# One score product per tile and a new order of transposes, scan, taps and GpSimd's work in the main loop of a decoder layer

**Profile.** How to read it: one execution, slowest core, us unless ns; L and a number is a source line. 1 busy time by engine, 2 the same in 40 slices (tenths; PEclk the granted TensorE clock), 3 DMA queues, 4 the chain that set the end, 5 groups by cost and what they waited for, 6 DMA issues and landing times. The chain is left out here.

```text
span 1085.4 us, 16766 instructions
## 1 busy us (share of the span) xinstructions
PE 985.3 (91%) x4716; PEld 738.6 (68%) x4716; DVE 894.0 (82%) x1333; ACT 586.2 (54%) x1177; POOL 358.8 (33%) x276
## 2 busy tenths in 40 slices
PE   4999789989998999999999899999999669979996
PEld 3666567767776777777777677677777424368885
DVE  6678599989998998999899899799989658873335
ACT  5554476656675675676567566566656223322221
POOL 0110123434443342443344344343334223422222
PEclk8999899999999999999999999899999869989998
DMA  8114144443543543535335344344433040010001
GB/s 304 38 46 132 51 137 155 143 148 117 162 129 116 159 132 116 174 118 168 122 118 173 116 140 151 116 137 154 141 123 108 13 109 1 0 35 1 1 1 39
DMA packets 95695, 117.89 MB, mean 109 GB/s; under 512 B 7892, under 2 KB 73980, under 8 KB 95118
## 3 DMA queue, kind: packets, MB, share of 16 engines
q1 hardware_dynamic: 95630, 117.20, 34.6%
HBM read 115.74 MB, written 1.44 MB: 108 GB/s over the span
## 5 line engine op out<-in xcount | busy, mean ns | idle before, releaser
L44 PE MATMUL bank<-x_hi,m_w_hi 128*128 128x512 f32 x512 | 214.4, 419 | 6.7 <-DVE m_w_lo L838 3.5
L44 PE MATMUL bank<-x_hi,m_w_lo 128*128 128x512 f32 x512 | 207.1, 405 | 0.0
L44 PE MATMUL bank<-x_lo,m_w_hi 128*128 128x512 f32 x512 | 206.7, 404 | 0.0
L985 POOL TENSOR_SCALAR_AFFINE_SELECT csb<-csb 128x1024 f32<-128x1024 f32 x64 | 78.9, 1233 | 331.0 <-POOLq L982 322.8
L847 DVE TENSOR_TENSOR m_sc<-m_ex,cb 128x384 f32<-128x384 f32 x256 | 174.3, 681 | 1.3 <-ACT m_ex L779 1.3
L582 DVE SCALAR_TENSOR_TENSOR m_v<-bank,conv_w,m_v 128x510 f32<-128x510 f32 (+2 forms) x192 | 141.8, 739 | 10.0 <-ACT m_v L819 2.7
L777 ACT ACTIVATE m_ex<-csb,ncs_tok 128x256 f32<-128x256 f32 x256 | 127.1, 496 | 5.0 <-issue 3.4
L968 POOL TENSOR_TENSOR m_o_lo<-m_raw_o,m_o_hi 128x512 fp32r<-128x512 f32 x64 | 116.7, 1824 | 26.5 <-ACT m_o_hi L811 26.3
L44 PEld LDWEIGHTS bank<-x_hi,m_w_hi 128*128 128x128 f32 x512 | 98.7, 193 | 38.9 <-issue 12.5
L697 PE MATMUL bank<-m_sc,m_x_tok 128*64 128x256 f32 (+1 forms) x1024 | 98.4, 334 | 20.8 <-DVE m_x_tok L855 20.3
L44 PEld LDWEIGHTS bank<-x_hi,m_w_lo 128*128 128x128 f32 x512 | 99.0, 193 | 23.9
(11 more groups left out here) (196 smaller groups left out, 1789.7 us busy)
## 6 DMA issues: line engine op xcount, KB each, us to landing
raw_main<-in_w_main SPq DMA_DIRECT2D x64, 512.0 KB, 3.4
csb<-cs_rows SPq DMA_DIRECT2D x64, 512.0 KB, 4.9
csb<-cs_rows SPq DMA_DIRECT2D x64, 256.0 KB, 5.4
m_raw_o<-in_w_out SPq DMA_DIRECT2D x64, 256.0 KB, 3.7
raw<-in_w_side SPq DMA_DIRECT2D x17, 256.0 KB, 2.7
feat<-in_ctx_tok SPq DMA_DIRECT2D x1, 1536.0 KB, 12.0
xt<-in_xt SPq DMA_DIRECT2D x4, 256.0 KB, 4.2
wk<-in_wk_t SPq DMA_DIRECT2D x1, 1024.0 KB, 6.8
```

Source lines behind the costliest of these rows:

```text
L44: ins = nc.tensor.matmul(out, w, x, start=first and n == 0, stop=last and n == len(pairs) - 1, skip_group_check=extra)
L985: nc.gpsimd.affine_select(out=diag, in_=diag, pattern=[[0, 8], [1, P]], base=0, channel_multiplier=-1, compare_op=ALU.is_ge, fill=masked). ...
```

**Starting point.**

| | before |
|---|---|
| median of 3 runs | 1088.81 us (1086.27 to 1089.35) |
| profiled execution | 1087.23 us, its span 1085.4 us |
| PE busy | 985.3 us (91%) |
| VectorE (DVE) busy | 894.0 us (82%) |
| ScalarE (ACT) busy | 586.2 us (54%) |
| GpSimd (POOL) busy | 358.8 us (33%) |
| mean granted clock of TensorE | 0.957 of full |

**Task.**

```python
proj = hidden_states @ in_proj_w.T                 # x: [2, 256, 512]
gate, xBC, dt = jnp.split(proj, [INTER, INTER + CONV_DIM], axis=-1)   # INTER = 128 heads * 64
conv = depthwise_conv(xBC, conv_w, taps=4) + conv_b
xBC = jax.nn.silu(conv)
x, Bm, Cm = jnp.split(xBC, [INTER, INTER + NG * SS], axis=-1)         # NG = 8 groups, SS = 128
...
Lmat = jnp.where(tri, jnp.exp(seg), 0.0)           # seg = cs[l] - cs[s], per head
scores = (C @ B.T) * Lmat                          # per head; C @ B.T is one per group
Y = scores @ (x * dt) + x * D
yg = Y * jax.nn.silu(gate)
rstd = jax.lax.rsqrt(jnp.mean(jnp.square(yg), over the 1024 columns of a group) + EPS)
return (yg * rstd * norm_w) @ out_proj_w.T
```

**Patch.** A step now begins with one score product for the whole tile (four before, spread over the step), then silu, then the taking of tokens, which was at its end; the taps stand together at its end. TensorE does gate, transposes, scan, x and the whole output projection in this order. ScalarE makes the exponentials of tile p within step p, and no longer one step later, so the rows are loaded and masked a step earlier. GpSimd waits for the score product before its sum of squares (now one step later) and the mask, and for `y_lo` before `o_lo`. The additions at a group's close are spread in another way.

```diff
@@ sync: the order of loads
             for j in range(2, 8):
+                if j >= 3:
+                    load_rows(0, j - 1)
                 load_w(0, j)
                 if j >= 4:
                     load_o(0, j - 3)
-                    load_rows(0, j - 2)
             with sp.Fori(1, GROUPS) as g:
                 for j in range(8):
+                    load_rows(*lag(g, j, 1))
                     load_w(g, j)
                     load_o(*lag(g, j, 3))
-                    load_rows(*lag(g, j, 2))
+            load_rows(GROUPS - 1, 7)
...
@@ tensor: scan and step
-                reach(pe, S["sc"], 4 * n + 4)
+                reach(pe, S["sc"], n + 1)
...
                     project(bank_gate, 0, j % 2).then_inc(S["gate_mm"], 1)
-                if U:
-                    scan(*lag(g, j, 2))
-                if A:
-
-                    reach(pe, S["x_silu"], p)
-                    project(bank_x, 1, j % 2).then_inc(S["x_mm"], 1)
-                if O:
-                    out_project(og, oj, (0, 1))
                 if T:
                     reach(pe, S["x_silu"], p)
                     reach(pe, S["x_tok"], p - 1)
...
                     ins.then_inc(S["tr"], 1)
+                if U:
+                    scan(*lag(g, j, 2))
+                if A:
+
+                    reach(pe, S["x_silu"], p)
+                    project(bank_x, 1, j % 2).then_inc(S["x_mm"], 1)
                 if O:
-                    out_project(og, oj, (2, 3))
+                    out_project(og, oj, range(TT))
...
@@ scalar: exps and step
                 if u == 0:
                     reach(act, S["mask"], n + 1)
-                reach(act, S["sc"], 4 * n + u - 3)
+                    reach(act, S["sc"], n)
...
                 if T:
-                    exps(*lag(g, j, 1), 0)
                     tanh_x(*lag(g, j, 1))
-                    exps(*lag(g, j, 1), 1)
-                if A:
-                    reach(act, S["gate_mm"], p + 1)
-
-                    reach(act, S["gate_s"], p - 1)
-                    nc.scalar.activation(gate_th[:, j % 2, :], bank_gate[:], ACT.Tanh, scale=0.5)\
-                        .then_inc(S["gate_th"], 1)
-                if T:
-                    exps(*lag(g, j, 1), 2)
-                    exps(*lag(g, j, 1), 3)
                 if U:
...
                     nc.scalar.activation(o_hi[:, uj % 2, :], raw_o[:, uj % 2, :], ACT.Copy).then_inc(S["o_hi"], 1)
+                if A:
+                    exps(g, j, 0)
+                    reach(act, S["gate_mm"], p + 1)
+
+                    reach(act, S["gate_s"], p - 1)
+                    nc.scalar.activation(gate_th[:, j % 2, :], bank_gate[:], ACT.Tanh, scale=0.5)\
+                        .then_inc(S["gate_th"], 1)
+                    for u in range(1, 4):
+                        exps(g, j, u)
+                if U:
                     reach(act, S["y_g"], n + 1)
...
@@ vector: scores and step
-            def scores(g, j, u):
+            def scores(g, j):
 
                 n = 8 * g + j
-                reach(dve, S["ex"], 4 * n + u + 1)
-                if u == 0:
-                    reach(dve, S["y_mm"], n - 1)
-                nc.vector.tensor_tensor(sc[:, j % 2, u, :], ex[:, u, :],
-                                        cb[:, bass.ds(g, 1), u % 2, :].rearrange("p a n -> p (a n)"), ALU.mult)\
+                reach(dve, S["ex"], 4 * n + 4)
+                reach(dve, S["y_mm"], n - 1)
+                both = cb[:, bass.ds(g, 1), :, :].broadcast_to([P, 2, BATCH, BLK])
+                nc.vector.tensor_tensor(sc[:, j % 2, :, :].rearrange("p (h b) n -> p h b n", h=2),
+                                        ex[:].rearrange("p (h b) n -> p h b n", h=2), both, ALU.mult)\
                     .then_inc(S["sc"], 1)
...
                 if T:
-                    scores(*lag(g, j, 1), 0)
+                    scores(*lag(g, j, 1))
                     silu(p - 1, lag(g, j, 1)[1])
-                    scores(*lag(g, j, 1), 1)
+                    take_tokens(p - 1, lag(g, j, 1)[1])
                 if A:
                     reach(dve, S["gate_th"], p + 1)
...
-                if closing:
-                    add_group(og, (0, 1))
                 if U:
...
                 if closing:
-                    add_group(og, (2, 3))
-                if T:
-                    scores(*lag(g, j, 1), 2)
+                    add_group(og, (0,))
                 if U:
                     reach(dve, S["y_a"], n + 1)
...
                         .then_inc(S["y_g"], 1)
+                if closing:
+                    add_group(og, (1,))
                 if A and not (isinstance(g, int) and g == GROUPS - 1 and j == 7):
                     halve(*((g, j + 1) if j < 7 else (g + 1, 0)))
+                if closing:
+                    add_group(og, (2, 3))
                 if U:
...
                     reach(dve, S["v0"], p + 1)
                     tap(1)
-                if T:
-                    scores(*lag(g, j, 1), 3)
-                if A:
                     reach(dve, S["conv"], 3 * p + 1)
                     tap(2)
                     reach(dve, S["conv"], 3 * p + 2)
                     tap(3)
-                if T:
-                    take_tokens(p - 1, lag(g, j, 1)[1])
...
@@ gpsimd: step
             def step(g, j, A, T, U, O):
+                p = 8 * g + j
                 og, oj = lag(g, j, 4)
-                if A:
-                    hide_future(g, j)
                 if oj == 7 and not (isinstance(og, int) and og < 0):
                     root(og)
+                if T:
+
+                    reach(pool, S["sc"], p)
+                if O:
+                    add_squares(*lag(g, j, 3))
+                if A and not (isinstance(g, int) and g == GROUPS - 1 and j == 7):
+                    hide_future(*((g, j + 1) if j < 7 else (g + 1, 0)))
                 if U:
                     ug, uj = lag(g, j, 2)
                     n = 8 * ug + uj
+
+                    reach(pool, S["y_lo"], n + 1)
                     reach(pool, ld_o[uj % 2], 16 * (4 * ug + uj // 2 + 1))
                     reach(pool, S["o_hi"], n + 1)
                     nc.gpsimd.tensor_tensor(o_lo[:, uj % 2, :], raw_o[:, uj % 2, :],
                                             o_hi[:, uj % 2, :].bitcast(F32), ALU.subtract).then_inc(S["o_lo"], 1)
-                    reach(pool, S["y_sq"], n + 1)
-                    if uj == 1:
-
-                        reach(pool, S["ss_mm"], ug)
-                        nc.gpsimd.tensor_tensor(sqa[:], sq[:, 0, :], sq[:, 1, :], ALU.add).then_inc(S["sq_sum"], 2)
-                    elif uj >= 2:
-                        reach(pool, S["sq_sum"], n)
-                        nc.gpsimd.tensor_tensor(sqa[:], sqa[:], sq[:, uj % 2, :], ALU.add).then_inc(S["sq_sum"], 1)
+
+            def add_squares(g, j):
+                n = 8 * g + j
+                reach(pool, S["y_sq"], n + 1)
+                if j == 1:
+
+                    reach(pool, S["ss_mm"], g)
+                    nc.gpsimd.tensor_tensor(sqa[:], sq[:, 0, :], sq[:, 1, :], ALU.add).then_inc(S["sq_sum"], 2)
+                elif j >= 2:
+                    reach(pool, S["sq_sum"], n)
+                    nc.gpsimd.tensor_tensor(sqa[:], sqa[:], sq[:, j % 2, :], ALU.add).then_inc(S["sq_sum"], 1)
...
             nc.gpsimd.memset(rstd[:], 0.0).then_inc(S["rstd"], 1)
+            hide_future(0, 0)
             steps(pool, step)
```

More of the change, by code:

```diff
@@ L667, in _ @@
                     load_o(0, j - 3)
-                    load_rows(0, j - 2)
             with sp.Fori(1, GROUPS) as g:
                 for j in range(8):
+                    load_rows(*lag(g, j, 1))
                     load_w(g, j)
                     load_o(*lag(g, j, 3))
-                    load_rows(*lag(g, j, 2))
+            load_rows(GROUPS - 1, 7)
             for j in range(3):
                 load_o(*lag(GROUPS, j, 3))
-                if j < 2:
-                    load_rows(*lag(GROUPS, j, 2))
         @block.tensor
```

**Predicted.** VectorE was taken to bind the main loop, then TensorE or a loop of waits; 14 us from ordinary steps and 7 from closings sum to 21 saved, giving 1067 us, range 1053 to 1083.

**After the run.** The kernel now needs 2.8% more time.

| | before | after |
|---|---|---|
| median | 1087.54 us (1082.93 to 1089.35, 4 runs) | 1118.84 us (1115.57 to 1120.84, 4 runs) |
| ratio to before | | 1.0285 (95% interval 1.0245 to 1.0325) |
| span of the profiled execution | 1085.4 us | 1117.8 us |
| VectorE busy | 894.0 us | 814.5 us |
| from the first gate product to the last (63 steps) | 705.9 us | 735.8 us |

A forecast was written before the change was run, and what follows sets the result against it.

The forecast's parts named there:

- the ordinary step: Main loop: steps fall from 10.7 to about 10.45 us, 56 times 0.25, a gain of 14 us.
- The chain itself: Loop of waits in a step, x's end through v0, taps, scores, silu, transposes, scan and x: 10.45 us.
- VectorE was read rightly: Main loop: freed of GpSimd's overlap, VectorE needs some 8.8 us of an 11.20 us step and no longer binds.
- The closing of a group: Closing step falls from 14.65 to 13.6 us by losing its wait for m_x_tok: 7 us over seven groups.
- TensorE would run slowly behind it again: At a group's close, TensorE may again run its next matmuls at 0.43 us instead of 0.23.
- The way to the other side: y_lo or last exponentials end after v0: steps 0.5 us over the sum, closings stay 14.65, kernel about 1103 us; slower 0.06.

**Why the prediction was wrong.**

The forecast was 1067 us, faster by 21; measured were 1118.84 us, 2.85% slower than before.

- **What the loss was.** ScalarE fetched its own code again at every back edge of the rolled loop (groups 1 to 6 as one body of eight steps), and the chain that sets the step had to wait for it. Queue 14 had 29 packets of 8192 bytes in 500 us, and two of them start between the branch and the next instruction at each of five back edges. As an estimate from 265 instructions and 128 to a packet, the body lay in four such pieces, and after the shifts, which took the fetches away, in three. From the branch to the next instruction went 5.2 to 7.0 us, to the tanh of x 7.5 to 9.2 us, and the tanh stands on the chain taps, tanh, silu, transposes, scan, x. TensorE stood still for up to 5.7 us and ran part of the next step at the lower clock: 0.87 of full over 12.8 us. Four do-nothing instructions at ScalarE's start took the changed kernel from 1118.8 to 1089.8 us, 64 of them to 1091.7 us; writing out ScalarE's loop alone gave 1083.4 us. That is 27 to 29 us of the 31 lost. This is shown; the count of pieces is an estimate. The kernel before fetches as many packets, 29, yet the same 64 instructions gave it nothing (1086.0 against 1086.4 us): its stall was 2.4 to 2.6 us long and hidden. By the same records a stall as short as that would have been hidden in the new order as well (an estimate: the first work at 2.9 us behind the branch, needed at 3.3), so it is the place of the loop in the code, and with it the length of the stall, that made the loss, more than the tanh standing first. No run changed the first instruction alone.
- **The step of the forecast that failed first** was the rule that the length of a step is the sum of the instructions on its chain, at the rates read from the middle of a group. It held no term for the back edge. The trace of the kernel before did have the signs: ScalarE idle with nothing to wait for that the profile shows ("issue") in five places, 0.4 to 0.9 us each, four of them right behind the back edge, and a queue of instruction packets. To ask what stands behind the back edge in the new order would have raised the doubt, though not its size, 27 to 29 us.
- **The second step that failed** was the ordinary step, forecast to fall from 10.7 to 10.45 us, a gain of 14 us. It was 10.70 us before, as read; it is 11.07 us in the changed kernel's rolled groups and 10.60 where the code is written out. So these steps lost time in rolled form, fetches or not: 36 of them took 399.1 us with 64 instructions ahead of the loop, against 386.2 us in the kernel before with the same 64. The terms, from start to start (us):

```
                      forecast   written out   rolled
x start to v0           3.12        3.12         3.25
v0 to the taps          0.76        0.81         0.94
taps                    2.3         2.23         2.44
scores                  1.65        1.67         1.67
silu and hand-over      0.83        0.73         0.73
transposes              0.36        0.59         0.59
scan                    1.45        1.45         1.45
sum                    10.45*      10.60        11.07
* as stated; the rounded terms add up to 10.47
```

  The chain itself was the right one, and TensorE's wait for the silu ahead of the transposes confirms it. The rolled form adds 0.47 us of register instructions between semaphore and work, since the chain has no slack to hide them: v0 0.13, first tap 0.13, the two others 0.21. With all loops written out the changed kernel took 1071.3 us, 20 us less than with the 64 instructions alone. The transposes, followed by the scan and not by long matmuls, took 0.59 instead of 0.36 us.
- **VectorE was read rightly.** Scores, `w_lo` and `y_lo` fell from 5.64 to 3.72 us a step (2.72, 1.61 and 1.31 before; 1.75, 1.22 and 0.75 after), since GpSimd's work no longer overlaps them: before, `y_lo` took 0.74 us without such an overlap and 1.75 with one. VectorE is busy for 9.0 us of a step (8.8 forecast) and no longer binds. But the ordinary step gained nothing from it, since the chain that binds next is as long as what bound before: 11.07 us rolled against 10.70, and 10.60 written out against 10.54.
- **The closing of a group** was forecast to gain 1 us, from 14.65 to 13.6, with TensorE perhaps at the lower clock again. It gained more: the two steps round a close took 26.66 us together before and 24.17 in the changed kernel, 2.5 us less. The wait for the taking of tokens went, as forecast. That TensorE would run slowly behind it again did not come true: the granted clock was 0.93 over two such steps before and 1.00 after. Without the fetches this gain and the loss in the ordinary steps cancel in the middle groups (543.7 us before, 544.1 us changed, both with the 64 instructions). That they cancel is chance.
- **The way to the other side** that was named had each step half a microsecond longer by late exponentials or a late `y_lo`. The size came true (11.07 less 10.45 is 0.62), the cause did not, nor did its closings that gain nothing: the steps are longer by register instructions and transposes, and ScalarE ended its exponentials 1 us before `y_hi` could start. That it comes near in size is luck.
- **Where the 52 us between forecast and measurement lie:** 27 in the fetches (taken out by the 64 instructions), 20 between that kernel and the one with all steps written out, most of them the register instructions, and 4 between the latter and the forecast (1071.3 less 1067). In these 4 a first group that takes 7 us longer than before and ordinary steps of 10.60 us instead of 10.45 are set off against closings that gained more than forecast.
- **What stays open:** why the first instruction behind the branch comes after 5.2 to 7.0 us in the changed kernel and after 2.4 to 2.6 us in the one before. Two packets of code start within this time in the one and one in the other, which is in keeping with a head on the last place of a piece, as estimated; whether data packets in their way add to it, no run here separates. Also not tried: another instruction than the tanh at the head of ScalarE's body.

**What to carry to other kernels.**

Before an order is judged in a rolled loop, shift the loop in the code by a few instructions and run it again: code may be fetched behind the back edge in every turn, and here the place of the loop decided whether, 29 packets in 500 us or 5 to 6, and it seems for how long, 5.2 to 7.0 us or 2.4 to 2.6. Look at which instruction stands first there on each engine, and how much slack the chain that sets the step leaves it. Add the register instructions of a rolled body, here 0.1 to 0.13 us each, to a chain that has no slack. And when the engine that binds is relieved, sum up the loop of waits that binds next before the gain is counted: here it was 10.6 to 11.1 us against the 10.7 of before. And sum up ordinary and closing steps apart, since a gain in the one hid a loss in the other here.

**What the runs showed of the hardware.**

- A ScalarE loop of 265 instructions went with 29 instruction packets of 8192 bytes in 500 us, or 5 to 6 after a shift by 64 or by 4 instructions; the time went from 1118.8 to 1091.7 and 1089.8 us. From the branch to the next instruction on ScalarE went 5.2 to 7.0 us with the fetch (2.4 to 2.6 in the kernel before), and 0.2 to 0.3 us without it. With ScalarE's loop written out one packet came for 121 to 134 of its instructions, 128 on average.
- As an estimate from these counts, the body of 265, where it lay in three pieces of 128 instructions, was not fetched again at its back edge (no packet from 295 to 700 us in both shifted kernels), and where it lay in four it was, with five packets a turn. No run shows how much code ScalarE holds beyond that.
- A register instruction between a semaphore and the work that needs its value costs 0.1 to 0.13 us on the chain: taps 2.52 us rolled, 2.31 us written out.
- TensorE's clock fell after an idle time of 4.6 us: 1.00 in the 9.2 us before the work went on, 0.87 in the 12.8 us from there (0.5 of full for 3.4 us of them), and the scan took 2.75 instead of 1.45 us.
- Three VectorE instructions between buffers in SBUF took longer while a GpSimd instruction overlapped them: `y_lo` 1.75 instead of 0.74 us, `w_lo` 1.66 instead of 1.22, a score product 0.92 instead of 0.55 (kernel before, 200 to 700 us). The taps (0.74 us) and `m_yg` (0.68), which read a PSUM bank, took the same with and without.
